# Attention-and-experts kernel: expert biases folded into the weights, 160-column panels, earlier loads of x and y

### Which function is being tuned?

```python
x = x0                                   # (B, T, D) = (4, 2048, 256), H = 128, 8 experts, top 2
xn = layernorm(x)
# attention: per token, a rank-one update of A and of M, in order over T
s_t = sum(k * q);  u = k / (norm(k) + EPS);  Au = A @ u;  denom = 1 + u @ Au
A = A - outer(Au, Au) / denom;  M = M + outer(v, s_t * Au / denom);  o = M @ q
attn = O @ Wo.T + bo
# experts: gate_sparse holds the two largest softmax gates, divided by their sum
y = einsum('bsi,eoi->bseo', xn, We) + be
ffn = einsum('bseo,bse->bso', y, gate_sparse)
out = x + attn + ffn
```

### What was edited?

The biases no longer come in by a product at the end. Normalised x sums to zero over its columns, so the first row of the expert weights is subtracted from all rows, the first column of the scattered x is set to 1, and the first weight row becomes expert bias plus output bias. The dense gates, their split, their transposes and the bias product go. The upper left 64 x 64 block of each problem is copied beside the lower right one (columns 64 to 127 of the upper rows), so that panels, updates and gathers take 160 columns instead of 224, and one gather product serves both halves. Chunks of x have five buffers instead of two, three of them loaded ahead of the expert stage; the first five chunks of the first expert output are loaded between the rounds. The two output additions are reordered, GpSimd's addition is in four parts, and the last chunk's store is in two.

```diff
+            if it % 2:
+                act_at.add((s, n, "M", it))
...
-                sp.dma_start(be_land[(E + 1) * n:(E + 1) * (n + 1), :], be_bo).then_inc(out_weights_loaded, 16)
+            for k in range(EARLY):
+                load_x_again(k)
...
+            sp.wait_ge(product, max(product_at.at[s, HALVES, "F", 0] for s in range(NS)))
+            sp.dma_start(first_row[:], we[0:1, :].rearrange("a n -> (a n)").partition_broadcast(P)).then_inc(fold_loaded, 16)
...
+                if n == PAIRS + SLOTS:
+                    for s in range(SLOTS):
+                        sp.wait_ge(ys_sent[s], uses(s, PAIRS) * 32)
+                    load_y0(0)
+                    load_y0(1)
+                elif n == FIRST_PAIRS + SLOTS:
+                    for k in range(2, XIN):
+                        load_y0(k)
...
+                gp.memset(rows_q[:, :, 2:3], 1.0).then_inc(labelled, 1)
...
+                elif step == "V" and it % 2:
+                    act.wait_ge(product, product_at.at[s, n, step, it])
+                    tiles = grp(pair_of(s)[it // 2])
+                    copy(GR[0:HALF, tiles, HALF:P], GR[0:HALF, tiles, 0:HALF]).then_inc(by_act, 1)
...
-                    copy(GR[:, grp(g), BLK * (j + 1):2 * P], pP[:, :, BLK * (j + 1):2 * P]).then_inc(panel_kept, 1)
+                    copy(GR[:, grp(g), right_of(j)], pP[:, :, right_of(j)]).then_inc(panel_kept, 1)
...
+            for c in range(DC):
+                st.done(v.tensor_tensor(we_sb[:, c], we_sb[:, c], first_row[:], ALU.subtract))
+            st.wait()
+            def fold_bias():
+                v.tensor_tensor(we_sb[0:1, 0].rearrange("p (e n) -> p e n", e=E), be_land[0:1],
+                                bo_land[0:1, :].unsqueeze(1).broadcast_to([1, E, D]), ALU.add).then_inc(we_folded, 1)
+            def take_blocks(part):
+                for h in range(2):
+                    rows64 = slice(HALF * h, HALF * (h + 1))
+                    ins = v.tensor_copy(work[rows64, part * (BLK // 2):(part + 1) * (BLK // 2)], pWork[part][0:HALF, :, h])
...
-                v.tensor_copy(work[:, 0:BLK // 2], pWork[:, 0:BLK // 2])
+                take_blocks(0)
+                if j == 0:
+                    fold_bias()
...
-                        v.tensor_tensor(GR[:, grp(g), BLK:2 * P], GR[:, grp(g), BLK:2 * P],
-                                        pU[:, :, BLK:2 * P], ALU.subtract).then_inc(update_done, 1)
+                        v.tensor_tensor(GR[:, grp(g), right_of(j)], GR[:, grp(g), right_of(j)],
+                                        pU[:, :, right_of(j)], ALU.subtract).then_inc(update_done, 1)
...
-                    for h in range(2):
-                        at = HALF * h + BLK * j
-                        ins = mm(pWork[HALF * h:HALF * (h + 1), c], GR[:, :, at + c], ident[:, at:at + BLK],
-                                 start=True, stop=True)
+                    ins = mm(pWork[c // (BLK // 2)][0:HALF, c % (BLK // 2)], GR[:, :, HALF + BLK * j + c],
+                             picks[:, :, BLK * j:BLK * (j + 1)], start=True, stop=True)
...
+                if j == 0:
+                    pe.wait_ge(we_folded, 1)
...
-                    ins = mm(pOut[:, b], gT[0:GROWS], bebo4[:, b], start=False, stop=True)
...
-                c0 = BLK * (j + 1)
+                c0 = right_of(j).start
...
-                gates_transpose(k + 1)
```

More of the change, by code:

```diff
@@ L121, in build @@
     Y_PARTS = ((0, 10), (10, 21), (21, 32))
-    Y_AFTER = 24
+    Y_AFTER = (24, 26)
     V_AFTER = SLOTS
+    XIN = 5
+    EARLY = 3
     x_v = x.rearrange("b (k p) d -> k p b d", p=P)
@@ L135, in build @@
     NIT64 = len(scales64) - 1
-    GROWS = B * 3 * (E + 1)
     X16 = 64.0
@@ L284, in build @@
         ident = sb("ident", [P, P])
-        gates = sb("gates", [P, NP, E + 1])
+        SD = sb("SD", [P, NP])
         with ExitStack() as s0:
@@ L291, in build @@
         wo_lo = sb("wo_lo", [P, D], F32R)
-        bebo4 = sb("bebo4", [GROWS, B, D], F32R)
-        g_parts = sb("g_parts", [P, NP, 3, E + 1])
         wo_land = sb("wo_land", [P, D])
[L295 to L299, removed]
+        xin = [sb(f"xpre{i}", [P, B, D]) for i in range(3)]
+        sb("pad_r", [P, 512])
         with ExitStack() as sm:
@@ L313, in build @@
                 PTm = sb_in(sw)("PTm", [P, B, P])
+            with ExitStack() as sw:
+                sb_in(sw)("skip_xs", [P, (SLOTS - MAIN_SLOTS) * (2 * ROW + 4)])
+                be_land = sb_in(sw)("be_land", [P, E, D])
             ring2 = sb("ring2", [P, QT_TILES, D + 4])
@@ L318, in build @@
             weight = sb("weight", [P, NP, RANKS])
-            chosen_w = sb("chosen_w", [P, NP // 2, E])
+            bo_land = sb("bo_land", [P, D])
             place = sb("place", [P, NQR, RANKS, QT_TILES], I32)
@@ L390, in build @@
                 psC = ps("psC", [P, RANKS, QT_TILES, E])
+            with ExitStack() as s2r:
+                first_row = sb_in(s2r)("first_row", [P, E * D])
             with ExitStack() as s2f:
@@ L418, in build @@
                 with ExitStack() as sw:
-                    xin = [sb_in(sw)(f"xin{i}", [P, B, D]) for i in range(2)]
+                    xin += [sb_in(sw)(f"xin{i}", [P, B, D]) for i in range(XIN - EARLY)]
                 work = sb("work", [P, BLK, BLK])
@@ L434, in build @@
                 upper = sb("upper", [P, P])
-                gst = sb("gst", [P, P])
             with ExitStack() as s3:
@@ L440, in build @@
                 pYb = ps("pYb", [P, BLK // 2, P])
-                pWork = pP[:].rearrange("p b n -> p (b n)").rearrange("p (c r) -> p c r", c=BLK)
+                pWork = [t[:].rearrange("p b n -> p (b n)").rearrange("p (c h r) -> p c h r", c=BLK // 2, h=2)
+                         for t in (pP, pU)]
+                picks = ident[:].rearrange("p (h r) -> p h r", h=2)
                 pXs = [pYb[:, 4 * i:4 * i + 4, :].rearrange("p (t c) m -> p t c m", c=DC) for i in range(2)]
@@ L451, in build @@
             ps = ps_in(s4)
-            gT = sb("gT", [P, P], F32R)
-            SD = sb("SD", [P, NP])
+            sb("pad_f", [P, 16])
             O_hi = sb("O_hi", [P, B, P], F32R)
@@ L461, in build @@
             pOut = ps("pOut", [P, B, D])
-            pG = ps("pG", [P, 512])
             pM = ps("pM", [P, B, H])
@@ L467, in build @@
         we_loaded = sem("we_loaded")
+        fold_loaded = sem("fold_loaded")
+        we_folded = sem("we_folded")
         consts_ready = sem("consts_ready")
@@ L502, in build @@
         table_ready = sem("table_ready")
-        gates_ready = sem("gates_ready")
         xsT_full = sem("xsT_full")
@@ L533, in build @@
         w_staged = sem("w_staged")
-        gates_split = sem("gates_split")
-        be_ready = sem("be_ready")
+        wo_ready = sem("wo_ready")
         out_weights_loaded = sem("out_weights_loaded")
-        gates_staged = sem("gates_staged")
-        gt_full = sem("gt_full")
-        gt_ready = sem("gt_ready")
         wt_full = sem("wt_full")
@@ L551, in build @@
         out_full = sem("out_full")
-        in_loaded = [sem(f"in_loaded{i}") for i in range(2)]
+        in_loaded = [sem(f"in_loaded{i}") for i in range(XIN)]
         v_loaded = sem("v_loaded")
@@ L568, in grp @@
             return bass.ds(k * B, B)
-        CONSTS1 = 14
-        CONSTS = 17
+        CONSTS1 = 13
+        CONSTS = 14
         def quarter(q):
@@ L601, in uses, with right_of @@
             return len(range(s, n, SLOTS))
+        def right_of(j):
+            return slice(HALF + BLK * (j + 1), 2 * P)
         def y_rows(j, h):
@@ L641, in _, with load_x_again, load_y0 @@
             sp.dma_start(wo_land[:], wo).then_inc(out_weights_loaded, 16)
-            for n in range(B * 3):
-                sp.dma_start(be_land[(E + 1) * n:(E + 1) * (n + 1), :], be_bo).then_inc(out_weights_loaded, 16)
+            def load_x_again(k):
+                sp.dma_start(xin[k % XIN][:], x_v[k]).then_inc(in_loaded[k % XIN], 16)
+            def load_y0(k):
+                if k >= 2:
+                    sp.wait_ge(in_summed, B * (k - 1))
+                sp.dma_start(yin0[k % 2][:], ys_v[0][k]).then_inc(in_loaded[k % XIN], 16)
+            for k in range(EARLY):
+                load_x_again(k)
             sp.wait_ge(tail_out, 16 * RANKS * E)
@@ L646, in _ @@
             sp.wait_ge(table_ready, 1)
+            sp.wait_ge(product, max(product_at.at[s, HALVES, "F", 0] for s in range(NS)))
+            sp.dma_start(first_row[:], we[0:1, :].rearrange("a n -> (a n)").partition_broadcast(P)).then_inc(fold_loaded, 16)
+            sp.dma_start(be_land[0:1], be_bo[0:E, :].unsqueeze(0)).then_inc(fold_loaded, 16)
+            sp.dma_start(bo_land[0:1, :], be_bo[E:E + 1, :]).then_inc(fold_loaded, 16)
             sp.wait_ge(by_dve, dve_at.n)
@@ L663, in _ @@
                     sp.dma_start(GR[:, grp(k), 0:P], v_dram[k]).then_inc(v_loaded, 16)
-            def load_first(k, par):
-                sp.dma_start(xin[par][:], x_v[k]).then_inc(in_loaded[par], 16)
```

(138 more changed lines are left out.)

### What does the profiler show before the change?

One profiled execution on the slowest core, in us unless ns is written; L12 is line 12 of the kernel. 1 busy time (PEld: TensorE's weight loads), 2 busy tenths in 40 slices (PEclk: granted clock), 3 DMA queues, 4 the chain that ended last, 5 costly groups with the idle time before them and its releaser, 6 DMA issues. The chain is left out here.

```text
span 757.5 us, 16495 instructions
## 1 busy us (share of the span) xinstructions
PE 702.4 (93%) x5389; PEld 601.7 (79%) x5389; DVE 530.4 (70%) x1214; ACT 416.6 (55%) x965; POOL 407.6 (54%) x442
## 2 busy tenths in 40 slices
PE   6898988987999999899999999999899979999995
PEld 3576655666998899799888878788788868999995
DVE  5789866789576948986659965154369964677686
ACT  4668766757748855993026545544236526444441
POOL 4003777647788778800237777720147878243442
PEclk9999997999999999999869999999999999999998
DMA  9602654302322271000057667630048875889997
GB/s 285 219 29 77 194 151 153 126 29 78 107 92 78 93 208 38 1 2 3 22 144 205 198 191 215 203 111 0 15 120 251 258 215 205 288 256 303 285 294 236
DMA packets 96894, 113.24 MB, mean 149 GB/s; under 512 B 8908, under 2 KB 87352, under 8 KB 96568
## 3 DMA queue, kind: packets, MB, share of 16 engines
q1 hardware_dynamic: 83000, 74.43, 34.2%
q0 software_dynamic: 13824, 37.91, 13.9%
HBM read 59.71 MB, written 52.59 MB: 148 GB/s over the span
## 5 line engine op out<-in xcount | busy, mean ns | idle before, releaser
L897 POOL DMA_INDIRECT ys<-xs x144 | 149.3, 1037 | 74.1 <-ACT xs L945 42.4
L755 POOL DMA_INDIRECT rows<-ring,place x128 | 125.2, 978 | 43.2 <-issue 41.0
L1802 PE MATMUL pYb<-we_sb,xsT 128*128 x576 | 146.0, 395 | 2.0 <-ACT xsT L945 1.0
L1802 PEld LDWEIGHTS pYb<-we_sb,xsT 128*128 128x128 f32 x576 | 104.8, 196 | 22.1 <-issue 9.8
L1623 PE MATMUL qb<-wq,qx 128*128 128x392 f32 x256 | 96.0, 524 | 11.0 <-DVE qkv L1206 11.0
L945 ACT ACTIVATE xs<-pYb,xs 128x256 f32<-128x256 f32 x144 | 60.4, 471 | 79.7 <-PE pYb L1802 79.7
L1623 PEld LDWEIGHTS qb<-wq,qx 128*128 128x128 f32 x256 | 49.1, 201 | 46.6 <-issue 14.5
L1412 DVE SCALAR_TENSOR_TENSOR Vr<-bank,twoI 128x512 f16<-128x512 f32 x123 | 74.8, 678 | 12.5 <-PE bank L1722 12.5
L945 ACT ACTIVATE xsT<-pYb 128x512 f32<-128x512 f32 x72 | 42.9, 597 | 53.3 <-PE pYb L1790 53.3
L929 POOL TENSOR_TENSOR xin<-xin,yin 128x1024 f32<-128x1024 f32 x16 | 38.6, 2413 | 61.6 <-DMA yin<-ys 61.5
L945 ACT ACTIVATE Xr<-bank 128x512 f16<-128x512 f32 x100 | 57.3, 612 | 9.9 <-PE bank L1735 7.6
(11 more groups left out here) (242 smaller groups left out, 1623.8 us busy)
## 6 DMA issues: line engine op xcount, KB each, us to landing
xs<-rows SPq DMA_DIRECT2D x144, 129.0 KB, 2.7
yin<-ys SPq DMA_DIRECT2D x32, 512.0 KB, 6.5
ring<-in_x SPq DMA_DIRECT2D x16, 512.0 KB, 8.7
xin<-in_x SPq DMA_DIRECT2D x16, 512.0 KB, 5.5
out<-obuf SPq DMA_DIRECT2D x16, 512.0 KB, 3.7
v_dram<-qkv SPq DMA_DIRECT2D x16, 256.0 KB, 2.6
GR<-v_dram SPq DMA_DIRECT2D x16, 256.0 KB
ys<-xs POOLq DMA_INDIRECT x144, 3.3
```

The costliest lines, as they stand in the source:

```text
L755: gp.indirect_dma_start(rows[r], bass.IndirectOffsetOnAxis(ap=place[:, q, r, t:t + 1], axis=0), ring[q % 3][:, t, columns(r)], None).then_ ...
L897: gp.indirect_dma_start(ys[r], bass.IndirectOffsetOnAxis(ap=xs[slot][:, t, id_of(r)].bitcast(I32), axis=0), xs[slot][:, t, x_of(r)], None) ...
L1802: ins = mm(pYs[n % 2][:, t], xsT[n % 2][:, t, c], we_sb[:, c, bass.ds(at, D)], start=(c == 0), stop=(c == DC - 1))
```

### How long did it take before?

| | us |
|---|---|
| median of 3 runs | 753.64 |
| lowest, highest | 752.57, 754.05 |
| profiled execution's own time | 759.23 |
| its span in the profile | 757.5 |
| TensorE busy in the span | 702.4 |
| VectorE busy | 530.4 |
| ScalarE busy | 416.6 |
| GpSimd busy | 407.6 |

### Did it help?

The kernel now needs 4.3% less time.

The changed kernel takes 721.88 us (median of 4 runs, 719.25 to 721.97) against 753.82 us before (752.57 to 754.05): a ratio of 0.957, 95% interval 0.955 to 0.960, so 32 us less.

A forecast was written before the change was run, and what follows sets the result against it. The prediction took TensorE to bound most of the span, with DMA also full from 640 us on. Savings of 10 + 3 + 3 + 13 + 1 = 30 us gave 724 us, 8 in 10 between 712 and 737.

The forecast's parts named there:

- Panels: Panel stage, taken as 47 us: 160 instead of 224 columns save 10 us, not 13, as VectorE's subtraction also takes time.
- First gather: Gather before the first experts: half the products save perhaps 7 us; weight-row subtraction and bias folding leave 3 us net.
- Second gather: Gather of the second round: half as many products were to save 3 us more.
- The first expert stage: Expert products after the first gather: the expert stages were to stay as they were.
- Last stage: From attention outputs to the end: dropped products and transfers moved earlier save 13 us, the split last store 1 us.
- split store: End of the last stage: storing the last chunk in two parts was to save 1 us.
- TensorE's floor: Last stage: TensorE at some 6 us a step keeps it near 98 us, so 13 us were counted.
- bias products and transposes: Last stage: 64 bias products and 16 transposes go, at 0.112 us per product, 9 us of TensorE.
- The other side, 758 us: Whole kernel: the case of ending slower, at about 758 us, chance of slower 0.03.
- late broadcast row: Start of the experts, slower case: the row arrives late and holds the experts at a low TensorE clock; no separate size.
- panels bound by evictions: Panel stage, slower case: evictions rather than columns set its time; no separate size.
- early loads slowing the experts: Expert stage, slower case: loads moved ahead of the last stage slow it; no separate size.

### Why was the prediction right?

The forecast of 724 us with a range of 712 to 737 held the measured 721.9 us. The main cause of the 32 us is less work and fewer waits on TensorE in two stages: the last stage, from 119.6 to 103.7 us in the profiles, and the panel stage, from 55.5 to 45.2 us. The two profiles are 40 us apart, 8 more than the medians; 26 of the 40 lie in these two stages, 5 ahead of the first gather, where traces of the same code differ by 4, and 9 from the first gather to the last stage outside the panels.

**Panels, forecast 10 us: right, from a stage that was dated wrong.** The forecast took the panels to run from 501 to 548 us, 47 us; by the first panel product and the last update they ran from 483.7 to 539.2 us, 55.5 us. By columns alone that would have become 40 us. It became 45.2, because, as the forecast argued, VectorE's update (0.82 us, estimated at 0.8) with its hand-overs is about as long as TensorE's half-step: TensorE waited ten times for it, 4.7 us. With panels, copies and updates at 224 columns again and all else changed, the kernel took 8.4 us more; with TensorE's products alone at 224, 5.9 us more. Columns are the larger part.

**First gather, forecast 3 us net: nearly right (2.0 us), by steps that were not.** Halving the number of products was to halve the gather, 7 us. But each product has twice the columns, and a half of the gather went from 4.9 to 3.8 us only. The 8 us between VectorE's two copies before also held transposes and waits for data. On the other side the subtraction of the first weight row (5.6 us, forecast 5) ran while TensorE gathered and transposed, and delayed the first copy by less than 2 us.

**Second gather, forecast 3 us: 2.1 us** for both halves. The second round, from the end of the panels to the first panel product of the last stage, lost 5.3 us (90.3 to 85.0). Another 1.7 us of that come from the clock, a term that the forecast left out: before, the granted clock fell to half right behind the gather of 64 narrow products, and the next eight expert products took 3.58 us; behind the merged products it stayed full in all seven traces, also with the panels at 224 columns, and they took 1.89 us. The last 1.5 us stay open. The first expert stage was expected to stay and lost 1.4 us (97.6 to 96.2), no more than its first eight products lost at half clock (3.78 against 1.99 us).

**Last stage, forecast 14 us with its split store: right in size (15.9 us), wrong in one reason.** The forecast read 272 and 292 GB/s as a DMA that was full, and so gave the transfers that moved ahead of the stage 18 us, cut to 13 by TensorE's floor; that the total came out is in part luck. DMA was not full: the changed kernel moved 333 GB/s there. With every early load put back into the stage, and the additions in the old order, the stage took 111.4 us at 333 GB/s with TensorE at a steady 6.28 us a step. So about 8 us came from dropping products and gates (11.9 us in the steps, less 3.4 us of a longer wait for the first data) and about 8 us from early data with the new order of additions, 5.5 of which are the first step's wait; the split last store, 1 us in the forecast, has no run of its own. This split is from single traces; by the timed runs the late loads in the old order cost 4 us with an interval of some 5 us either way. A projection product put back, alone, cost 5 us: the step is now TensorE's.

The forecast priced bias products and transposes at TensorE's 9 us, and that term held: where nothing waited, TensorE's step went from 6.91 to 6.28 us, 9 us over the stage. What it did not see is a coupling. Before, the gates of a chunk were laid out by GpSimd behind its sum of the previous chunk, so TensorE's first transpose of a step could wait for a load by way of two engines (a 7.4 us load, a 2.4 us sum, the layout, then the transpose, in the chain of waits). It did so three times, 2.7 us in all.

**The other side, 758 us,** was to come from a late broadcast row, panels bound by evictions and early loads slowing the experts. The first and the last did not show: the weights were ready at 377.2 us, before the gather ended at 378.8, the first expert products ran at nearly full clock, and that stage got no longer. The second showed in part: TensorE's 4.7 us of waits for updates.

### What carries over to other kernels?

Before calling a stage bound by DMA from its bandwidth, ask what waits for a load and along which in-order queue: here a small job queued behind a data-dependent sum stalled TensorE three times, and without it and the bias products the same loads in the same stage left TensorE no gap. Order of use and lead of loads belong together: with the new order of additions, which frees PSUM by the sum that arrives last, late loads cost 18 us at two chunks of lead and 3 us at five; with the old order they cost 4 us at two. When counting products, count columns too, date a stage by its own first and last instructions, and look at the granted clock behind a stretch that is reshaped.

### What did the runs show of the hardware?

Merging two products of 32 columns into one of 64 saved 22%, not half: 64 products in 4.89 us (0.076 us each) against 32 in 3.83 us (0.120 us each), the granted clock full in both. The clock did not set these times: in the first gather before, 64 such products took 4.92 us at a granted clock of 0.50. What does set them no run shows. The Trainium skill, page "TensorE: Matmul & The Clock Gate", section "Step-by-step: what each phase is for", says that products in a row cost as many cycles as columns stream in; by that alone nothing would be saved and half the clock would double the time, and the trace agrees with neither.

The granted clock behind the gather went with it. Behind the 64 narrow products of the second gather's last half it fell to the lower of its two levels, 1.2 GHz, for some 3.4 us (means of 0.69 and 0.88 over two windows of 4 us); behind the 32 wider ones it stayed at 2.4 GHz in seven traces of seven. Before has one trace, and no run changes the gather alone.

VectorE's time went with the size of GpSimd's operations. The scaling of V by VectorE (128 x 512, both inputs in SBUF) had a median of 1.79 us before, when GpSimd's sums lasted 2.36 us each, and 0.68 us after, when they came in four parts of 0.74 us; VectorE's addition with both inputs in SBUF took 1.69 us beside those parts and 1.22 us without, while the one that reads PSUM kept 1.21 us. The Trainium skill, page "SBUF — State Buffer", section "SBUF: two separate sides", says that a VectorE operation with two SBUF inputs and a GpSimd operation that reads SBUF exclude each other for a whole instruction; the trace agrees (a scaling that began at 721.62 us, beside a sum that lasted to 722.99 us, took 1.92 us). TensorE waited for such a scaling once, 1.0 us before the last chunk; what the rest is worth no run here shows.
